# Opening the rotary attention under the last expert tiles of a two-layer decoder, and routing the second token half sooner

## The chip, the cores and the metric

The kernel runs on one NeuronCore of a Trainium2 chip, as one program in Bass. The metric is the device time of an execution in microseconds. Three timed executions of the kernel before gave 628.1, 629.4 and 633.17 us; the median is 629.4 us. A further execution was profiled: 632.81 us, of which the trace spans 631.0 us at a mean granted TensorE clock of 0.915.

The engines are PE (TensorE), DVE (VectorE), ACT (ScalarE), POOL (GpSimd) and SP (SyncE, which here only issues DMAs). Each runs its own list of instructions in order and waits on semaphores.

## The reference

Two decoder layers on x of shape (4, 256, 128), float32, each sublayer as x + f(layernorm(x)):

```python
x = x + scan(ln(x))                    # h = h @ A + x Bm, then W_ctx
x = x + cross0(ln(x), ctx)             # 16 heads of 8, blocks of 128 keys
x = x + moe(ln(x))                     # 8 experts, top 2, F = 512
x = x + rotary(ln(x))                  # 16 heads of 8, no mask, rope on q and k
x = x + box(ln(x), ctx, boxes)         # 16 heads of 64, bias from box geometry
x = x + tanh(ln(x) @ W @ A1 @ A2 + b)

# moe:
probs = softmax(x @ gate_w); top_p, top_i = top_k(probs, 2)
w = top_p / sum(top_p)
h = gelu(einsum('bnd,edf->benf', x, w1)); out = einsum('benf,efd->bend', h, w2)
y = sum over the two chosen experts of w * out

# rotary:
q, k, v = x @ w_q.T, x @ w_k.T, x @ w_v.T     # (b, s, 16, 8)
q, k = rope(q), rope(k)
y = softmax(q k^T / sqrt(8)) v @ w_o.T
```

## The kernel before

The 1024 tokens are 8 tiles of 128 (NT), two halves of 4 tiles each; a half is two batches of 256. Each sublayer is one `nc.Block`, and all engines meet at the end of a block before any goes on. `k.x` holds the residual stream, `k.z` the normalised tokens, `k.zT` their transposes.

**A norm** is split over the engines: DVE does `norm_stats` and `norm_root` (L144 to L163) and two of a half's four tiles of z (L169), ACT the other two (L176), PE transposes all four (`norm_tensor`, L221), and DVE (`norm_zT_vector`, L208, first half) or ACT (`norm_zT_scalar`, L213, second half) copies the result out of PSUM.

**Cross and rotary attention** (`narrow_*`) follow one list, `narrow_plan`: A transposes of the split q and k, S scores for the row maxima, M transposes of the maxima, X scores for the exponent, P times v, T transposes of the output, which DVE mixes (`mix`, L1116 to L1126 for cross). In the cross attention's last batch the plan holds U, L and C too: transposes of the expert sublayer's z for the first half, gate logits, and counts of tokens per expert; `ROUTE_AT` says after which X step. DVE turns them into a slot for each token and expert (`route_pick_vector`, `route_slots_vector`, `route_shares_vector`, `route_owners_vector`), and POOL scatters token rows to `slots` in DRAM with 8 indirect DMAs (L1514). SP then loads the slots back in 4 DMAs (`load_slots`, L1522), in the block of the cross attention for the first half.

**The experts** (`moe_phase`) take each half as 15 tiles of 128 slots, 30 in all. For tile j PE computes `hidden(j)` (4 products against slotT, L1674) and, one step later, `expert(j - 1)` (4 products, L1683). ACT does gelu (L1641), DVE weighs the result out of PSUM (L1599) and copies the weights of tile j + 4 into a ring of 4 (`copy_weights`, L1393), POOL stores each tile's rows to DRAM with an indirect DMA (L1581). The slots are transposed in chunks (`transpose_chunk`, L1664), each chunk one ahead of its use. The second half's norm, logits and counts run among tiles 2 to 6, its 8 scatters stand on POOL ahead of the store of tile 7 (`ROUTED_BY`), and its first chunk is transposed in the step of tile 11. When a half's 15 stores have landed SP loads its rows back (L1571) and DVE adds them to x (`add_half`, L1595): the first half at tile 24 (`HOME_AT`), the second behind tile 29, as the last work of the block.

**The rotary attention opens** with z, the transposes, the projections of q and k (L1239), the rotation on DVE (`rope`, L1734 to L1741) and the split of q and k into bfloat16 parts, high and middle on ACT (L904, L913), rest and low on DVE (L921, L927). Then the plan begins with A (L947). POOL clears the padding of the parts with two memsets first (L869, L870). `keep_warm` (L232) gives PE products whose result nobody reads.

## Time and profile before

| what | value |
|---|---|
| time of three runs | 628.1, 629.4, 633.17 us |
| time and span of the profiled execution | 632.81 us, 631.0 us |
| PE busy | 502.7 us (80%) |
| DVE, ACT, POOL busy | 381.8, 266.3, 130.6 us |
| experts, first `hidden` to last `expert` | 172.57 to 247.51 us |
| first rotary transposes of q and k | 273.05 us |
| mean granted clock | 0.915 |

An engine's share over the whole span says little here: the kernel is a row of sublayers, and each has its own bound. What counts is where PE, which does most of the work, stands idle at the joints, and what it waits for there. In a row of the timeline the two first numbers are the start in microseconds from the span's start and the length; the bracket at the end is the idle time of that engine before the row and the instruction that ended it. PEclk 1.00 is 2.4 GHz, 0.50 is 1.2 GHz.

### The profile page before, as it was taken

The page shows a single profiled execution, that of the slowest core. Times are in us where ns is not written, and L with a number is a line of the kernel's source. Part 1 is how long each engine was busy: PE and PEld are TensorE (multiplying, and loading weights), DVE is VectorE, ACT ScalarE, POOL GpSimd, SP SyncE. Part 2 cuts the span into 40 slices and gives each one's busy share as a digit, 9 for nine tenths or more (in the row PEclk, how much of TensorE's full clock was granted, in tenths as well). Part 3 has the DMA queues.
Part 4 walks back from the last instruction along what each step waited for, and adds up shares of the span by engine and source line. Part 5 has one row for each costly group of instructions (what it writes and reads, how often), then busy time and mean ns, then how long its engine had stood idle before and what let it go on. Part 6 is the DMA issues. An engine that isn't in the chain of part 4 may idle for free. (4 is left out here: it accounts for less than half of the span.)

```text
span 631.0 us, 11681 instructions
## 1 busy us (share of the span) xinstructions
PE 502.7 (80%) x4654; PEld 355.9 (56%) x4658; DVE 381.8 (61%) x849; ACT 266.3 (42%) x371; POOL 130.6 (21%) x134
## 2 busy tenths in 40 slices
PE   4966668887395696447689978799899999999794
PEld 3844425544295696324345455585587668657562
DVE  6375796887565265577768547366626644662644
ACT  3554454667262132145457743363147125323112
POOL 2580000000526545400000025307201500000000
PEclk9998687999699799687789988899999999999999
DMA  9200000410321331660000011005501630360001
GB/s 288 98 0 1 2 0 3 188 80 3 98 83 39 102 100 47 218 114 1 2 1 3 1 34 34 1 2 122 78 1 68 67 33 3 93 73 1 2 1 34
DMA packets 29001, 33.39 MB, mean 53 GB/s; under 512 B 3412, under 2 KB 25588, under 8 KB 28628
## 3 DMA queue, kind: packets, MB, share of 16 engines
q1 hardware_dynamic: 27188, 28.62, 18.3%
q0 software_dynamic: 1472, 3.03, 1.4%
q10 hardware_dynamic: 288, 1.00, 0.5%
q8 instruction: 38, 0.62, 0.4%
q14 instruction: 15, 0.12, 0.1%
HBM read 24.19 MB, written 10.44 MB: 55 GB/s over the span
## 5 line engine op out<-in xcount | busy, mean ns | idle before, releaser
L2187 DVE SCALAR_TENSOR_TENSOR box_e<-ps,box_e 128x512 f32<-128x512 f32 x64 | 41.0, 685 | 44.0 <-PE ps L2057 44.0
L2136 ACT ACTIVATE box_e<-ps 128x1024 f32<-128x1024 f32 x32 | 32.8, 1024 | 60.2 <-PE ps L2041 59.7
L1047 ACT ACTIVATE cross_e<-ps 128x1024 f32<-128x1024 f32 x32 | 32.7, 1022 | 30.6 <-PE ps L971 30.5
L2172 DVE TENSOR_REDUCE box_top<-ps 128x4 f32<-128x1024 f32 x32 | 38.5, 1215 | 10.2 <-PE ps L2025 10.0
L1047 ACT ACTIVATE rotary_e<-ps 128x1024 f32<-128x1024 f32 x32 | 32.8, 1024 | 27.0 <-PE ps L971 26.5
L1142 DVE TENSOR_REDUCE rotary_top<-ps 128x4 f32<-128x1024 f32 x32 | 37.9, 1219 | 6.2 <-PE ps L953 5.6
L1142 DVE TENSOR_REDUCE cross_top<-ps 128x8 f32<-128x1024 f32 x32 | 37.7, 1220 | 5.6 <-PE ps L953 5.1
L2123 ACT ACTIVATE box_factors<-ps 128x512 f32<-128x512 f32 x16 | 9.6, 597 | 74.6 <-PE ps L2076 74.6
L2025 PE MATMUL ps<-box_k,box_q 64*128 64x256 f32 x256 | 36.6, 413 | 2.8 <-DVE box_top L2172 2.5
L2036 PE MATMUL ps<-box_q,box_k 64*128 64x256 f32 x256 | 35.8, 399 | 0.7 <-DVE box_top3T L2176 0.5
L2057 PE MATMUL ps<-box_sums,box_pairs 42*128 42x128 f32 x512 | 35.3, 278 | 0.9 <-DVE box_e L2187 0.9
L1674 PE MATMUL ps<-slot_columns,tile_weights 128*128 128x128 f32 x240 | 34.2, 290 | 0.2 <-issue 0.2
L2057 PEld LDWEIGHTS ps<-box_sums,box_pairs 42*128 42x128 f32 x512 | 31.1, 187 | 5.5 <-issue 5.4
L2025 PEld LDWEIGHTS ps<-box_k,box_q 64*128 64x128 f32 x256 | 23.4, 195 | 17.1 <-issue 7.0
L1683 PE MATMUL ps<-tile_weights,hidden 128*128 128x128 f32 x240 | 32.6, 281 | 0.0
L1641 ACT ACTIVATE hidden<-ps 128x512 f32<-128x512 f32 x30 | 17.9, 597 | 33.5 <-PE ps L1674 33.4
L1674 PEld LDWEIGHTS ps<-slot_columns,tile_weights 128*128 128x128 f32 x240 | 31.6, 206 | 0.5 <-issue 0.4
L1514 POOL DMA_INDIRECT slots<-token_rows,slot_index x8 | 8.0, 1003 | 111.7 <-DVE token_rows L1479 109.6
L2089 PE MATMUL ps<-box_e,box_v 128*64 128x256 f32 x256 | 30.6, 383 | 0.0
L1393 DVE COPY tile_weights<-expert_weights 128x1024 f32 x30 | 21.2, 709 | 15.2 <-issue 9.0
L1683 PEld LDWEIGHTS ps<-tile_weights,hidden 128*128 128x128 f32 x240 | 30.1, 197 | 0.0
L221 PE MATMUL ps<-const,z 128*128 128x128 f32 x48 | 10.7, 358 | 23.5 <-DVE z L169 22.9
(303 smaller groups left out, 1087.1 us busy)
## 6 DMA issues: line engine op xcount, KB each, us to landing
expert_weights<-in_experts SPq DMA_DIRECT2D x1, 4096.0 KB, 13.4
box_pairs<-pair_features SPq DMA_DIRECT2D x64, 64.0 KB
pair_features<-late_box_feat SPq DMA_DIRECT2D x3, 1024.0 KB, 3.9
wide<-in_wide SPq DMA_DIRECT2D x4, 512.0 KB, 5.4
slots<-in_empty_slots SPq DMA_DIRECT2D x2, 975.0 KB, 12.1
late_box_rows<-in_box_rows SPq DMA_DIRECT2D x3, 512.0 KB, 4.9
box_pairs<-size_waves SPq DMA_DIRECT2D x16, 80.0 KB
pair_features<-early_box_feat SPq DMA_DIRECT2D x1, 1024.0 KB, 5.1
```

What stands on the lines that cost most here:

```text
L1047: act.activation(n.e[:, r % 4, :, :].rearrange("p g c -> p (g c)"), k.ps[:, bank:bank + 2, :].rearrange("p a c -> p (a c)"), ACT.Exp, scal ...
L1142: ins = dve.tensor_reduce(out, k.ps[:, bank:bank + 2, :].rearrange("p r (h a c) -> p (r h) a c", h=2, a=kinds), AX_X, ALU.max)
L1393: dve.tensor_copy(m.w[j % WEIGHT_RING][:, :], m.experts[:, bass.ds(column, 2 * F)]).then_inc(m.w_copied, 1)
L1674: mm = pe.matmul(k.ps[:, HIDDEN_BANKS[n], tile(c)], m.w[j % WEIGHT_RING][:, tile(c)], slotT[:, tile(j)], start=True, stop=True)
L1683: mm = pe.matmul(k.ps[:, OUT_BANKS[j % len(OUT_BANKS)], 0:D], h[:, j % len(HIDDEN_BANKS), tile(c)], m.w[j % WEIGHT_RING][:, F + c * D:F + ...
L2025: mm = pe.matmul(k.ps[:, bank + h % 2, j // 2 * S:j // 2 * S + S], q2[r, h // 2, tile(item[2])], k2[r, h // 2, :], start=True, stop=True)
L2036: pe.matmul(k.ps[:, bank + h % 2, j // 2 * S:j // 2 * S + S], k2[r, h // 2, tile(item[2])], q2[r, h // 2, :], start=(j < 2), stop=False, s ...
L2057: mm = pe.matmul(out[:, :, j, :], pairs[at, u % 2, NG4 * item[3] + j, :], sums[at, NG4 * item[3] + j, :], start=True, stop=True)
L2089: mm = pe.matmul(k.ps[DK * side:DK * side + DK, 6 + n % 2, c % 2 * S:c % 2 * S + S], v2[:, b % 2, kb, h, :], e[:, (KB * b + kb) % 3, h, :] ...
L2136: ins_ = act.activation(e[:, (KB * b + item[2]) % 3, 4 * item[3]:4 * item[3] + 4, :].rearrange("p (c a) q -> p a c q", a=2), k.ps[:, bank: ...
L2172: ins_ = dve.tensor_reduce(top[:, t, 4 * item[3]:4 * item[3] + 4].rearrange("p (c a) -> p a c", a=2), k.ps[:, bank:bank + 2, :].rearrange( ...
L2187: ins_ = dve.scalar_tensor_tensor(out=part, in0=k.ps[:, G_BANK + 2 * (n % 2) + r, :] .rearrange("p (h q) -> p h q", h=H), scalar=1e-6, in1 ...
```

## The change

Four things move.

1. **Routing.** In the cross attention's last batch U, L and C stand after X steps 1, 2 and 5 (were 2, 4 and 6), and the two T of batch 2 at steps 5 and 6 (were 1 and 3). POOL scatters 6 of the first half's 8 rows of slots there and 2 in the experts' block; the loads of the slots move to the experts' block too. The second half's norm runs before tile 0, its logits follow `hidden(0)`, its counts `hidden(3)`, its scatters stand ahead of the store of tile 2, and its first two chunks are transposed at tile 15.
2. **Weighing.** `expert_out` is scaled out of PSUM by ACT (`weigh`), not by DVE. `slotT` is a ring of two chunks.
3. **The first half's opening.** `add_half(0)` comes after the weight copy of tile 26, then the rotary statistics, root and z between the copies of tiles 27 to 29. PE transposes z at tile 27 and projects q and k at tile 29 into banks 0 and 2; rotation and split end the experts' block. POOL clears the parts at the block's start.
4. **The second half.** SP loads its results first thing in the rotary block, and DVE adds them and takes their statistics after ("M", 0, 0). The rotary block's own opening is the projection of v into bank 7, in place of norm, projections and 21 products of `keep_warm`.

```diff
-ROUTE_AT = {2: "U", 4: "L", 6: "C"}
+ROUTE_AT = {1: "U", 2: "L", 5: "C"}
+MIX_AT = (5, 6)
...
         if item == ("M", 0, 0):
+            if home:
+                home()
+                norm_stats(dve, k, s, 1)
             norm_root(dve, k, s, 1)
             norm_z_vector(dve, k, s, 1)
...
             sp.dma_start(m.experts[:, :], ins["experts"]).then_inc(m.experts_loaded, 16)
-            load_slots(sp, k, m, 0)
...
-            route_scatter_pool(pool, k, m, 0)
+            route_wait_pool(pool, m, 0)
+            route_scatter_pool(pool, k, m, 0, range(SCATTERS_EARLY))
...
-Z_AFTER, LOGITS_AFTER, COUNTS_AFTER = 2, 4, 6
-ROUTED_BY = 7
-HOME_AT = 24
-SIZES_AT = 19
+SCATTERS_EARLY = 6
+LOGITS_AFTER, COUNTS_AFTER = 0, 3
+ROUTED_BY = 2
+HOME_AT = 22
+SIZES_AT = 14
+TURN_AT = 27
...
         @block.gpsimd
         def _(pool):
+            route_scatter_pool(pool, k, m, 0, range(SCATTERS_EARLY, CHOICES * HT))
             box_cosine_pool(pool, box, 0)
+            narrow_prepare(pool, turned, rotary)
...
-            for j in range(SLOT_TILES):
-                dve.wait_ge(m.expert_ready, j + 1)
-                dve.tensor_scalar(y[:, j, :], k.ps[:, OUT_BANKS[j % len(OUT_BANKS)], 0:D], slot_rows(j)[:, D + 1:D + 2], None,
-                                  ALU.mult).then_inc(weighted, 1)
-                if j + WEIGHT_RING < SLOT_TILES:
-                    copy_weights(dve, m, j + WEIGHT_RING)
+            for j in range(SLOT_TILES - WEIGHT_RING):
+                copy_weights(dve, m, j + WEIGHT_RING)
...
                 elif j == HOME_AT:
-                    add_half(0)
+                    add_half(dve, k, turn, 0)
                 elif j == HOME_AT + 1:
-                    norm_stats(dve, k, norm_sems(k, "rotary"), 0)
+                    norm_stats(dve, k, rotary, 0)
                 elif j == HOME_AT + 2:
-                    norm_root(dve, k, norm_sems(k, "rotary"), 0)
-            add_half(1)
+                    norm_root(dve, k, rotary, 0)
+                elif j == HOME_AT + 3:
+                    norm_z_vector(dve, k, rotary, 0)
+            norm_zT_vector(dve, k, rotary, ROUTE_BANK)
+            dve.wait_ge(rotary.proj_ready, 1)
+            rotary_turn_vector(dve, k, turned, rotary, ROUTE_BANK, 0, "q")
+            dve.wait_ge(rotary.proj_ready, 2)
+            rotary_turn_vector(dve, k, turned, rotary, CHUNK_BANK, 0, "k")
+            for which in "qk":
+                split_vector_rest(dve, turned, rotary, which, 0)
+            for which in "qk":
+                split_vector_low(dve, turned, rotary, which, 0)
...
+            def weigh(j):
+                act.wait_ge(m.expert_ready, j + 1)
+                act.activation(y[:, j, :], k.ps[:, OUT_BANKS[j % len(OUT_BANKS)], 0:D], ACT.Copy,
+                               scale=slot_rows(j)[:, D + 1:D + 2]).then_inc(weighted, 1)
...
+                if j >= 1:
+                    weigh(j - 1)
...
+                elif j == TURN_AT - 1:
+                    norm_z_scalar(act, k, rotary, 0)
...
+            norm_tensor(pe, k, s, 1, ROUTE_BANK)
             transpose_chunk(0)
             transpose_chunk(1)
             for j in range(SLOT_TILES + 1):
+                if j == HALF_TILES:
+                    transpose_chunk(len(CHUNKS))
+                    transpose_chunk(len(CHUNKS) + 1)
+                    expert(j - 1)
...
+                    elif j == TURN_AT:
+                        norm_tensor(pe, k, rotary, 0, ROUTE_BANK)
+                    elif j == TURN_AT + 2:
+                        wait_zT(pe, rotary, 0)
+                        project_half(pe, k, rotary, ROUTE_BANK, k.zT, k.w["wq1"], 0)
+                        project_half(pe, k, rotary, CHUNK_BANK, k.zT, k.w["wk1"], 0)
...
+            load_half(sp, k, turn, 1)
             load_ahead(sp, k, ahead, ins)
...
-            norm_tensor(pe, k, s, 0)
-            keep_warm(pe, k, 3)
-            wait_zT(pe, s, 0)
-            project_half(pe, k, s, 2, k.zT, W["wq1"], 0)
-            project_half(pe, k, s, 4, k.zT, W["wk1"], 0)
-            project_half(pe, k, s, 0, k.zT, W["wv1"], 0)
-            keep_warm(pe, k, 18)
+            project_half(pe, k, s, VALUES_BANK, k.zT, W["wv1"], 0)
```

How the order moves, at three places. The first is PE in the experts, where the second half's slots come in (`slot_rows_late` holds them; ring numbers of the weights stand in the names). Before, in the steps of tiles 11 and 12:

```order
L1683 MATMUL ps<-tile_weights_1,hidden 128x128 x4
L1674 MATMUL ps<-slot_columns,tile_weights_3 128x128 x4
L1664 MATMUL ps<-const,slot_rows_late 128x128
L1683 MATMUL ps<-tile_weights_2,hidden 128x128 x4
L1674 MATMUL ps<-slot_columns,tile_weights_0 128x128 x4
L1683 MATMUL ps<-tile_weights_3,hidden 128x128 x4
```

and with the change, in the steps of tiles 14 to 16:

```order
L1733 MATMUL ps<-tile_weights_1,hidden 128x128 x4
L1714 MATMUL ps<-const,slot_rows_late 128x128 x3
L1733 MATMUL ps<-tile_weights_2,hidden 128x128 x4
L1724 MATMUL ps<-slot_columns,tile_weights_3 128x128 x4
L1724 MATMUL ps<-slot_columns,tile_weights_0 128x128 x4
L1714 MATMUL ps<-const,slot_rows_late 128x128 x4
L1733 MATMUL ps<-tile_weights_3,hidden 128x128 x4
```

The first transpose of the second half stood behind `hidden(11)` and ahead of 4 tiles of the first half that needed nothing of it; now it stands behind `hidden(14)` and `expert(13)`, and takes the second chunk with it.

The second place is DVE behind the weight copy of tile 26 (ring place 2). With the change it reads:

```order
L1405 COPY tile_weights_2<-expert_weights 128x1024
L1554 TENSOR_TENSOR x<-x,token_out 128x512 x2
L1404 TENSOR_LOAD weight_column
L1404 ISA x2
L1405 ISA
L1405 COPY tile_weights_3<-expert_weights 128x1024
L144 BN_STATS stats<-x 128x6 x4
L147 BN_AGGR mv<-stats 128x2 x4
```

and further down, with the copy of tile 29 between:

```order
L1405 COPY tile_weights_1<-expert_weights 128x1024
L169 TENSOR_SCALAR z<-x,mv,rstd 128x128 x2
L208 COPY zT<-ps 128x512
L1774 TENSOR_TENSOR z<-ps,const 128x512
L1777 TENSOR_TENSOR z<-ps,const 128x256 x2
L1781 TENSOR_TENSOR rotary_full<-z 128x512
L1774 TENSOR_TENSOR z<-ps,const 128x512
L1777 TENSOR_TENSOR z<-ps,const 128x256 x2
L1781 TENSOR_TENSOR rotary_full<-z 128x512
```

Before, the two adds of the first half stood there as well, and statistics and root behind them, but z, its transposes and the rotation belonged to the next block, behind the adds of the second half. The copies of tiles 27 to 29 now stand behind the adds, the statistics and the root.

The third place is SP from the cross attention (`in_experts`) on. Before:

```order
L1260 DMA expert_weights<-in_experts 128x8192
L1522 DMA cross_full<-slots_0 128x130
L1522 DMA cross_full<-slots_0 128x2x130
L1522 DMA cross_full<-slots_0 128x4x130
L1522 DMA cross_full<-slots_0 128x8x130
L1253 UNCONDITIONAL_BRANCH
L1561 UNCONDITIONAL_BRANCH
L524 DMA pair_features<-early_box_feat 128x2x1024
L1522 DMA slot_rows_late<-slots_1 128x130
```

and with the change:

```order
L1272 DMA expert_weights<-in_experts 128x8192
L1265 UNCONDITIONAL_BRANCH
L1595 UNCONDITIONAL_BRANCH
L1536 DMA cross_full<-slots_0 128x130
L1536 DMA cross_full<-slots_0 128x2x130
L1536 DMA cross_full<-slots_0 128x4x130
L1536 DMA cross_full<-slots_0 128x8x130
L524 DMA pair_features<-early_box_feat 128x2x1024
```

The loads of the first half's slots were ahead of the meeting of the engines at the cross attention's end (the branch in the middle) and are now behind it, and the store of the box pairs stands behind them. POOL's 8 scatters ahead of that meeting are 6 now, and the other 2 are its first work in the experts.

## Rows read from the trace of the kernel before

**Rows 1.** Windows of core 0; columns: window, length, busy PE, PEld, DVE, ACT, POOL, clock, DMA.
```profile
165.00:170.80 5.80, 0.00 (x0) 0.00 (x0) 0.75 (x2) 0.00 (x0) 1.87 (x2) 0.50 0.26 69
...
198.40:209.80 11.40, 0.00 (x0) 0.00 (x0) 0.41 (x1) 0.55 (x1) 8.65 (x10) 0.71 0.19 56
209.80:213.30 3.50, 3.47 (x17) 3.50 (x18) 0.88 (x2) 0.28 (x1) 1.12 (x2) 0.50 0.99 273
213.30:247.60 34.30, 34.21 (x304) 33.98 (x303) 22.51 (x56) 12.49 (x22) 16.59 (x17) 1.00 0.23 72
...
273.05:282.20 9.15, 3.29 (x48) 2.31 (x49) 6.92 (x11) 3.22 (x3) 0.00 (x0) 0.79 0.64 123
282.20:294.20 12.00, 10.34 (x86) 6.90 (x88) 7.04 (x19) 5.52 (x7) 0.00 (x0) 0.59 0.02 4
```

**Rows 2.** Timeline, cross attention's end and the experts' start (start, us, engine, work, idle).
```profile
157.02 1.19 POOL L1514 DMA_INDIRECT slots<-token_rows,slot_index  x1 [109.59 <-DVE token_rows L1479]
157.32 0.26 DVE L1116 TENSOR_TENSOR cross_mix_tmp<-ps,cross_block_weights 128x16 f32<-128x16 f32 x2 [0.55 <-PE ps L1003]
...
159.61 0.26 DVE L1116 TENSOR_TENSOR cross_mix_tmp<-ps,cross_block_weights 128x16 f32<-128x16 f32 x2
...
165.06 0.69 DVE L1219 TENSOR_TENSOR x<-x,ps 128x512 f32<-128x512 f32 x1
...
168.53 1.87 SPq L1522 DMA_DIRECT2D cross_full<-slots  x4
...
170.84 0.45 PE L1664 MATMUL ps<-const,cross_full 128*128 128x128 f32 x1 [5.89 <-PEq L1253]
...
172.57 3.54 PE L1674 MATMUL ps<-slot_columns,tile_weights 128*128 128x128 f32 x16
...
176.12 0.61 DVE L169 TENSOR_SCALAR z<-x,mv,rstd 128x128 f32<-128x128 f32 x2
```

**Rows 3.** Timeline, the second half's routing and the gap in the experts.
```profile
193.49 0.16 DVE L1479 TENSOR_TENSOR token_rows_late<-moe_odds,moe_share 128x4 f32<-128x4 f32 x1
...
197.51 1.42 POOL L1514 DMA_INDIRECT slots<-token_rows_late,slot_index  x1 [0.30 <-issue]
...
205.55 0.96 POOL L1514 DMA_INDIRECT slots<-token_rows_late,slot_index  x1 [0.30 <-issue]
...
207.94 1.87 SPq L1522 DMA_DIRECT2D slot_rows_late<-slots  x4
...
209.83 0.45 PE L1664 MATMUL ps<-const,slot_rows_late 128*128 128x128 f32 x1 [11.51 <-DMA slot_rows_late<-slots]
```

**Rows 4.** Timeline, two expert tiles in steady state.
```profile
236.77 0.60 ACT L1641 ACTIVATE hidden<-ps 128x512 f32<-128x512 f32 x1 [1.19 <-PE ps L1674]
...
238.56 0.60 ACT L1641 ACTIVATE hidden<-ps 128x512 f32<-128x512 f32 x1 [1.19 <-PE ps L1674]
```

**Rows 5.** Timeline, DVE during the last expert tiles: statistics and root.
```profile
243.64 0.87 DVE L144 BATCH_NORM_STATS2 stats<-x 128x6 f32<-128x128 f32 x4
...
247.38 0.16 DVE L163 SCALAR_TENSOR_TENSOR shift<-mv,rstd 128x4 f32<-128x4 f32 x1
```

**Rows 6.** Timeline, from the last expert tile to the first rotary transposes.
```profile
245.50 2.01 PE L1683 MATMUL ps<-tile_weights,hidden 128*128 128x128 f32 x16
...
256.75 1.42 DVE L1595 TENSOR_TENSOR x<-x,token_out 128x512 f32<-128x512 f32 x2 [8.30 <-DMA token_out<-expert_rows]
...
258.68 1.80 POOL L869 MEMSET rotary_q_parts<- 128x2048 bf16 x1 [6.99 <-POOLq L1545]
...
258.72 1.91 DVE L169 TENSOR_SCALAR z<-x,mv,rstd 128x128 f32<-128x128 f32 x2 [0.55 <-PEq L1545]
...
264.83 0.69 DVE L1734 TENSOR_TENSOR z<-ps,const 128x512 f32<-128x512 f32 x1 [1.17 <-PE ps L1239]
...
273.05 0.62 PE L947 MATMUL ps<-identb,rotary_q_parts 128*128 128x128 bf16 x8 [2.64 <-ACT rotary_v L1766]
```

**Rows 7.** Timeline, PE at the second half's transposes inside the rotary attention.
```profile
285.70 1.09 PE L221 MATMUL ps<-const,z 128*128 128x128 f32 x4 [1.17 <-DVE z L169]
```

More of the change, by code:

```diff
@@ L1510, in route_scatter_pool @@
     pool.wait_ge(m.slots_ready, i + 1)
-    for c in range(CHOICES):
-        for t in range(HT):
-            n = c * HT + t
-            pool.indirect_dma_start(k.slots[i], bass.IndirectOffsetOnAxis(m.slot[:, i, n:n + 1].bitcast(U32), 0),
-                                    m.rows[i][:, c, t, :], None).then_inc(m.scattered[i], 16)
+def route_scatter_pool(pool, k, m, i, which):
+    for n in which:
+        pool.indirect_dma_start(k.slots[i], bass.IndirectOffsetOnAxis(m.slot[:, i, n:n + 1].bitcast(U32), 0),
+                                m.rows[i][:, n // HT, n % HT, :], None).then_inc(m.scattered[i], 16)
 def load_slots(sp, k, m, i):
@@ L1524, in load_slots, with add_half, load_half, moe_phase @@
           .then_inc(m.slots_loaded[i][n], 16)
-Z_AFTER, LOGITS_AFTER, COUNTS_AFTER = 2, 4, 6
-ROUTED_BY = 7
-HOME_AT = 24
-SIZES_AT = 19
-def moe_phase(nc, k, ins, box, m):
+SCATTERS_EARLY = 6
[4 more added lines that the diff above has]
+TURN_AT = 27
+def add_half(dve, k, turn, i):
+    step = Steps(dve, k)
+    dve.wait_ge(turn.out_loaded[i], 16 * CHOICES)
+    of = slice(HT * i, HT * i + HT)
+    for c in range(CHOICES):
+        step(dve.tensor_tensor(k.x[:, of, :], k.x[:, of, :], turn.back[:, c, :, :], ALU.add))
+def load_half(sp, k, turn, i):
+    sp.wait_ge(turn.out_stored[i], 16 * HALF_TILES)
+    for c in range(CHOICES):
+        first = c * T + i * (T // 2)
+        sp.dma_start(turn.back[:, c, :, :], k.expert_out[first:first + T // 2, :].rearrange("(t p) d -> p t d", p=P))\
+          .then_inc(turn.out_loaded[i], 16)
+def moe_phase(nc, k, ins, box, m, turn):
     s = norm_sems(k, "moe")
@@ L1542, in moe_phase @@
     weighted = k.sem("moe_weighted")
-    out_stored = [k.sem(f"moe_out_stored_{i}") for i in range(2)]
-    out_loaded = [k.sem(f"moe_out_loaded_{i}") for i in range(2)]
+    turned, rotary = turn.n, turn.s
     with ExitStack() as ctx:
@@ new lines, in _, with rotary_turn_vector @@
+                if j >= 1 and j != HALF_TILES:
+                    expert(j - 1)
+def rotary_turn_vector(dve, k, n, s, bank, i, which):
+    step = Steps(dve, k)
+    src = k.ps[:, bank, :].rearrange("p (b c) -> p b c", b=2)
+    pairs = k.ps[:, bank, :].rearrange("p (b c two) -> p b c two", b=2, two=2)
+    by_cos = n.att[:, 0:4, :].rearrange("p t c -> p (t c)")
+    by_sin = n.att[:, 4:8, :].rearrange("p t c -> p (t c)")
+    sin = k.const[:, CONST_AT["sin"]].rearrange("p (c two) -> p c two", two=2)
+    dve.tensor_tensor(by_cos.rearrange("p (b c) -> p b c", b=2), src,
+                      k.const[:, CONST_AT["cos"]].unsqueeze(1).broadcast_to([P, 2, KB * P]), ALU.mult)
+    for even in range(2):
+        ins = dve.tensor_tensor(by_sin.rearrange("p (b c two) -> p b c two", b=2, two=2)[:, :, :, even],
+                                pairs[:, :, :, 1 - even],
+                                sin[:, :, even].unsqueeze(1).broadcast_to([P, 2, KB * P // 2]), ALU.mult)
+    step(ins)
+    dve.tensor_tensor(n.full[which][:, 4 * i:4 * i + 4, :].rearrange("p t c -> p (t c)"), by_cos, by_sin,
+                      ALU.add).then_inc(s.full_ready[which], 1)
+    dve.wait_ge(s.full_ready[which], i + 1)
@@ new lines, in rotary_ahead, with sb @@
+def rotary_ahead(nc, k, ctx):
+    def sb(name, shape):
+        return ctx.enter_context(nc.sbuf_tensor(name, shape, F32, side="right"))
+    turn = Parts()
+    turn.parts = sb("rotary_parts", [P, NT * H * SEG])
+    turn.full = sb("rotary_full", [P, 2 * T])
+    turn.back = sb("token_out", [P, CHOICES, HT, D])
+    turn.n = narrow_inputs(k, turn.parts, turn.full)
+    turn.s = narrow_sems(k, "rotary", 1)
+    turn.out_stored = [k.sem(f"moe_out_stored_{i}") for i in range(2)]
+    turn.out_loaded = [k.sem(f"moe_out_loaded_{i}") for i in range(2)]
+    return turn
@@ L1709, in rotary_phase @@
+VALUES_BANK = 7
+def rotary_phase(nc, k, ins, ahead, turn):
+    s = turn.s
     W = k.w
     with ExitStack() as ctx:
-        n = narrow_buffers(nc, k, ctx, "rotary", 1)
+        n = narrow_buffers(nc, k, ctx, "rotary", 1, turn.parts, turn.full)
         n.gaps = False
```

170 lines of the change are left out of this document (69 added, 101 removed).

## The prediction

> **What bounds the kernel now.** I read first the page's slices of busy time, which put PE's empty places around 170, 205 and 255 us; then the windows of those stretches; then the timeline inside each, for what ended the idle time of PE. The chain of waits on the page follows back only the last few microseconds and says nothing of this place.
>
> In steady state the experts are PE's: PE is busy for 34.21 of 34.30 us at full clock [rows 1], and a tile takes 238.56 - 236.77 = 1.79 us, while ACT waits 1.19 us of that for PE [rows 4]. Three joints leave PE idle. At the cross attention's end PE does nothing for 5.8 us [rows 1], and the next block starts at 170.84: the sum into x ended at 165.06 + 0.69 = 165.75, but SP was still issuing loads until 168.53 + 1.87 = 170.40 [rows 2]. In the middle of the experts PE waits 11.51 us for the second half's first slots [rows 3]: its transpose stands in the step of tile 11, and the data comes 16 us after the shares are ready at 193.65, since 8 scatters stand one behind the other on POOL, the last from 205.55. Behind it 3.50 us of products run at clock 0.50 [rows 1]. Between the last expert product, 247.51, and the first rotary transposes, 273.05, lie 25.5 us in which PE only serves a chain: stores and loads of the second half until the adds at 256.75, the meeting, z, projections, rotation, split [rows 6].
>
> **The change part by part.** The sum is made against the profiled execution, 632.81 us.
>
> *Opening of the experts, +4.8.* The meeting no longer waits for SP, but for the sum into x. The mixes of batch 2 go behind the routing on DVE, so four mixes stand in a row at its end; one takes 159.61 - 157.32 = 2.3 us [rows 2]. Before, two of them filled DVE's waits. I estimate the sum into x 1.5 us later; bounds 0 (PE frees its waits as well) and 3. With 0.55 us from the adds' end at 258.17 to the next block's first DVE work, at 258.72 [rows 6], the blocks meet at 165.75 + 1.5 + 0.55 = 167.8, not 170.8. But now the second half's norm comes ahead of `hidden(0)`: from 170.8 DVE needed until 176.12 + 0.61 = 176.73 for z, 5.9 us [rows 2], so z would be there at 173.7. POOL clears the parts just then, with two memsets that stood elsewhere: beside such a memset of 1.80 us two z tiles took 1.91 [rows 6], alone 0.61 [rows 2]; +1.3, bounds 0 and 3. From z on, about 0.7 us for the rest of the transposes and ACT's copy, and the 172.57 - 170.84 = 1.7 us from the first slot transposes to `hidden(0)` [rows 2]: 177.4, against 172.57. The last 2 scatters and SP's loads behind the meeting (0.96 + 0.30 = 1.26 us a scatter [rows 3], and 4 to 5 us from the last one to the transposes) end at about 174, under the norm.
>
> *The experts, -7.3.* The wait of 11.5 us goes, and with it half of the 3.50 us at half clock, 1.75: -13.3. The scatters must be done: in steps of 1.79 us, `hidden(15)` comes about 32 us after `hidden(0)`. The shares came 193.65 - 172.57 = 21.1 us after it; the counts stand three tiles sooner, -5.4, and the picks no longer alternate with tiles, some 3 more by estimate: 13. 8 scatters are 10.1 us, and from the last one to the transposes it was 209.83 - 205.55 = 4.3 us [rows 3]. That is 27, with 5 to spare. What replaces the wait: the exchange of two chunks through one bank, 0.5; the projections of q and k inside the stage, as many PE records as two of the steps of 0.9, 1.8; and a **new wait of 3.6 us at tile 27**. PE gets from the end of `expert(22)` to the transposes of z in 7 steps of 0.9, 6.3 us. DVE in that time has to do the copy of tile 26, two adds (1.42 us [rows 6]), statistics and root (247.54 - 243.64 = 3.9 us less an interposed weighing, 3.6 [rows 5]), z at 0.6, and the copies of tiles 27 to 29, 1.06 us each with the load of their column (estimated from the 1.79 us that a tile leaves): 9.9 us. Bounds 0 and 5. -13.3 + 0.5 + 1.8 + 3.6 = -7.4; an own norm goes and another comes. I take -7.3.
>
> The weighing moves from DVE to ACT, and I cost it at nothing: gelu takes 0.60 of 1.79 us [rows 4], and even a second 0.60 fits in the 1.19 us of wait. PE waits for it only three tiles later.
>
> *From the last expert product to the rotary transposes, 25.5 to 8.3: -17.2.* q is projected 2.7 us ahead of the last product. From there to the transposes it was 273.05 - 264.83 = 8.2 us [rows 6], DVE's rotation and the split in turn with ACT; ACT has two weighings in its way, +0.5; then the meeting 0.5, and the projection of v, 8 records, 1.8 at half clock. -2.7 + 8.7 + 0.5 + 1.8 = 8.3.
>
> *Inside the attention, +2.7.* The adds and statistics of the second half, 1.42 + 0.87 + 0.4 us, which were hidden or ahead, now stand on DVE before root and z, and PE waited for that z already (1.17 us at 285.70 [rows 7]). Bounds 0 and 2.7. The data is there: SP's load is issued at the meeting, 10 us earlier.
>
> *Clock, +1.9.* `keep_warm` is gone. Before, the window from 273.05 had clock 0.79 and the next 0.59 [rows 1]; now PE idles some 7 us, and the window at 198.40 shows what it finds after such a stand: the next one ran at 0.50. So the first transposes and scores run at 1.2 GHz, some 2 us of full-clock work twice as long. Bounds 0, as the scores then wait for DVE anyway, and 4. The Trainium skill, "TensorE: Matmul & The Clock Gate", part 1, says that the engine drops to 1.2 GHz when it has been idle and climbs again only with sustained work; by it alone nothing of the 1.9 us would be hidden, and the trace agrees in that 0.50 follows the idle window.
>
> Sum: 4.8 - 7.3 - 17.2 + 2.7 + 1.9 = -15.1 us, 617.7 against 632.81. The median of the runs is 3.4 us below the profiled execution, so the time is 629.4 - 15.1 = 614.3, **614 us**.
>
> **The rivals.** One per cent, about what a measurement of this kernel can tell from no change, is 6.3 us.
>
> *POOL's queue is too slow (14%).* Its 8 scatters now run beside DVE's weight copies, and the one at 197.51 that did so took 1.42 us, the later 0.96 [rows 3]. At 1.72 us from one to the next all scatters take 3.7 us more: still in time. But the 13 stores of the first half behind them take 6.0 more, 9.7 together. At 1.26 us they end 13 + 10.1 + 16.4 = 39.5 us after `hidden(0)`, and the rows are back some 6 us later; the adds come at about 50, since 23 and a half tiles take (74.9 - 13.3) / 30 = 2.05 us each with all that stands between them, and a copy follows. That is 5 to spare, so the rows would come 5 us late, with three weight copies queued behind the adds on DVE and PE behind those: 614 + 5 = 619. The Trainium skill, "SBUF — State Buffer", the box on DVE blocking DMA in "SBUF: two separate sides", says that a copy of this kind on DVE locks GpSimd out while it writes descriptors. By that rule every such DMA meets a copy here, and the trace agrees at 1.42 against 0.96 us.
>
> *ACT becomes the bound (7%).* Were gelu and weighing in series with PE after all, a tile would take 0.35 to 0.44 us more, 30 of them some 11 us: 625. Against it stands ACT's 1.19 us of wait.
>
> *Half clock through the experts (4%), the case of a slower kernel.* A tile at 1.2 GHz takes 1.79 us more. PE had 1.00 for 34 us without a pause. Now ACT's two table loads for the odds fall into tiles 3 to 5, DVE's new wait at tile 27, and the routing ahead of tile 4. If these pauses kept the clock down, the gain of 15.1 us would be gone from the ninth tile at half clock on; with 18 tiles it is 629.4 - 15.1 + 32 = 646 us. Before, the stretch with the same pauses and table loads came back to full clock each time, so I give it little.
>
> *The pauses close better than I think (15%).* DVE has no wait at tile 27 (-3.6), the memsets miss the norm (-1.3), the clock is up (-1.9): 614 - 6.8 = 607.
>
> **How the numbers follow.** 60% for the forecast, whose own range is 610 to 618 (the bounds of the mixes, the wait at tile 27 and the clock do not add up all at once); 15% for 607, 14% for 619, 7% for 625, 4% for 646. The range that leaves out no more than 2 in 10 is 606 to 620. Faster by over 1% are the first three cases, 89%; within 1% the fourth, 7%; slower 4%.
>
> **What the profile after should show.** No wait of PE over 1 us at the first transposes of `slot_rows_late`, and clock 1.00 behind them. The engines meet at the cross attention's end some 3 us sooner, but `hidden(0)` comes later than 172.57 by 3 to 6 us. First to last expert product 66 to 70 us, not 74.9. A wait of PE for DVE's z at tile 27, 2 to 5 us. From the last expert product to the rotary transposes 7 to 10 us, not 25.5. Clock near 0.5 at them. The box attention unchanged. I would be wrong if POOL's stores of the first half end behind tile 22, if ACT's wait for PE in a tile falls to nothing, or if the rotary attention from its first transposes on takes over 6 us longer than before.

## The result, and the profile after

The changed kernel takes **626.8 us** (median of 9 runs, 623.4 to 628.1), the one before 629.4 us in the same comparison: a ratio of 0.9934, 95% interval 0.9916 to 0.9952. The forecast was 614 us, its range 606 to 620; the gain is real, but a sixth of the one forecast. The profiled executions differ by more, 632.81 against 627.0 us, since the one of before lay 3.4 us above its median and the one of after 0.2 above its own. So 9.3 us are missing in the trace (5.8 where 15.1 were expected), and the rest, 3.2 us, is the distance of before's profiled execution from its median, which the prediction carried over to the changed kernel as if it were a constant.

To place the 9.3 us, both traces are cut at the same events, the first of which is the cast of the first half's targets (`route_targets_vector`, right behind the first half's z in both). "Forecast" is the prediction's own term, times are in us.

| stretch | before | after | moved | forecast |
|---|---|---|---|---|
| start to the cast | 142.96 | 142.43 | -0.5 | 0 |
| cast to the end of the sum into x | 22.79 | 27.56 | +4.8 | +1.5 |
| end of that sum to `hidden(0)` | 6.82 | 12.75 | +5.9 | +3.3 |
| `hidden(0)` to the end of the last `expert` | 74.94 | 73.30 | -1.6 | -7.3 |
| from there to the first rotary transposes | 25.54 | 8.02 | -17.5 | -17.2 |
| from there to the end | 357.95 | 361.15 | +3.2 | +4.6 |
| sum | 631.0 | 625.2 | -5.8 | -15.1 |

The timeline of the changed kernel shows the first loss where the cross attention ends (columns as in [rows 2]):

```profile
155.98 0.39 PE L977 MATMUL ps<-cross_q,cross_k 64*128 64x256 bf16 x4 [3.25 <-DVE z L1135]
...
156.64 1.02 ACT L1056 ACTIVATE cross_e<-ps 128x1024 f32<-128x1024 f32 x1 [3.85 <-PE ps L980]
...
159.44 3.65 PE L1012 MATMUL ps<-const,cross_oT 128*128 128x128 f32 x16 [0.79 <-ACT cross_oT L1049]
...
161.48 0.26 DVE L1125 TENSOR_TENSOR cross_mix_tmp<-ps,cross_block_weights 128x16 f32<-128x16 f32 x2 [3.32 <-PE ps L1012]
...
169.30 0.69 DVE L1231 TENSOR_TENSOR x<-x,ps 128x512 f32<-128x512 f32 x1 [0.20 <-PE ps L1221]
```

PE waits 3.25 us for DVE's z, since the last batch's work needs the bank that a mix of batch 2 frees, and that mix now stands behind the routing. ACT waits behind PE. So the 16 products of the last transposes start 17.0 us behind the cast instead of 13.2, and they run at half clock: 3.65 us, where the trace of before has 1.94:

```profile
156.17 1.94 PE L1003 MATMUL ps<-const,cross_oT 128*128 128x128 f32 x16 [0.81 <-ACT cross_oT L1040]
```

DVE waits 3.32 us for them. The sum into x starts at 169.30 instead of 165.06 [rows 2].

The second loss is the norm at the experts' opening:

```profile
172.57 0.38 DVE L147 BATCH_NORM_AGGREGATE mv<-stats 128x2 f32<-128x6 f32 x4
172.99 3.00 DVE L157 TENSOR_SCALAR var<-mv 128x4 f32<-128x4 f32 x1
173.15 1.06 POOL L403 TENSOR_SCALAR early_box_feat<-early_box_feat 128x1024 f32<-128x1024 f32 x1
174.13 1.83 POOL L873 MEMSET rotary_parts<- 128x2048 bf16 x1
174.48 1.87 SPq L1536 DMA_DIRECT2D cross_full<-slots  x4
176.01 1.80 POOL L874 MEMSET rotary_parts<- 128x2048 bf16 x1
176.02 1.82 DVE L158 TENSOR_SCALAR rstd<-var 128x4 int32<-128x4 int32 x1
...
180.24 1.16 PE L221 MATMUL ps<-const,z 128*128 128x128 f32 x4 [11.04 <-DVE z L169]
```

`var` and `rstd` are operations on 128x4 numbers. They take 3.00 and 1.82 us beside POOL's cosine and its two memsets, and end just as the memsets do, `var` with the first and `rstd` with the second. SP's loads of the slots were issued at 174.48 and are not what PE waits for: it waits 11.04 us for z. And that z finds PE at half clock (windows, columns as in [rows 1]; the second row is 10 us from `hidden(0)` on, the last one from the wait at tile 27 on):

```profile
171.00:182.70 11.70, 1.82 (x7) 1.34 (x8) 8.96 (x24) 1.64 (x4) 6.43 (x5) 0.50 0.61 182
182.74:192.74 10.00, 10.00 (x51) 10.00 (x51) 3.23 (x15) 5.22 (x8) 0.94 (x1) 0.53 0.01 5
192.00:219.00 27.00, 25.28 (x227) 24.85 (x227) 12.79 (x31) 16.61 (x33) 17.71 (x17) 1.00 0.28 80
246.50:256.00 9.50, 9.47 (x68) 9.20 (x68) 3.46 (x7) 2.30 (x5) 2.10 (x3) 0.82 0.05 16
```

In the 10 us behind `hidden(0)` the mean clock is 0.53, though PE is busy all the time; before the change it was 0.83 in the same stretch:

```profile
172.57:182.57 10.00, 10.00 (x77) 10.00 (x77) 6.12 (x27) 7.16 (x12) 1.96 (x3) 0.83 0.41 150
```

The gap in the middle of the experts is gone. PE's first transposes of the second half's slots meet their data, with a wait of 0.51 us for ACT where there were 11.51 us [rows 3], and the clock is 1.00 on both sides:

```profile
216.98 0.27 PE L1714 MATMUL ps<-const,slot_rows_late 128*128 128x128 f32 x1
...
217.76 0.44 PE L1714 MATMUL ps<-const,slot_rows_late 128*128 128x128 f32 x2 [0.51 <-ACT slot_columns L1666]
```

The third loss stands at tile 27:

```profile
237.03 1.41 DVE L1554 TENSOR_TENSOR x<-x,token_out 128x512 f32<-128x512 f32 x2
...
238.31 0.60 ACT L1686 ACTIVATE hidden<-ps 128x512 f32<-128x512 f32 x1 [0.53 <-PE ps L1724]
...
239.18 0.69 DVE L1405 COPY tile_weights<-expert_weights 128x1024 f32 x1 [0.75 <-PE ps L1733]
...
239.79 0.86 DVE L144 BATCH_NORM_STATS2 stats<-x 128x6 f32<-128x128 f32 x4
...
241.83 0.69 DVE L1405 COPY tile_weights<-expert_weights 128x1024 f32 x1 [0.76 <-DVE mv L147]
...
245.53 0.69 DVE L1405 COPY tile_weights<-expert_weights 128x1024 f32 x1 [0.75 <-DVE shift L163]
...
246.13 0.60 DVE L169 TENSOR_SCALAR z<-x,mv,rstd 128x128 f32<-128x128 f32 x2
...
246.53 1.16 PE L221 MATMUL ps<-const,z 128*128 128x128 f32 x4 [4.68 <-DVE z L169]
...
247.48 1.92 PE L1733 MATMUL ps<-tile_weights,hidden 128*128 128x128 f32 x8
```

PE waits 4.68 us for z and runs 2 to 3 us at half clock afterwards (`expert(26)` 1.92 us, where 1.06 is usual). The gelu row, with 0.53 us of wait, is what the weighing left of ACT's 1.19 us [rows 4]. The turn to the rotary attention is as forecast: first rotary transposes 8.0 us behind the last expert product, at half clock for the most part (3.43 us for 32). The second half's norm costs PE 3.93 us of wait for the second half's z, against 1.17 us [rows 7]:

```profile
262.21 2.04 PE L1251 MATMUL ps<-weights,zT 128*128 128x128 f32 x8 [6.18 <-PEq L1576]
...
264.05 3.43 PE L956 MATMUL ps<-identb,rotary_parts 128*128 128x128 bf16 x32
...
268.59 0.57 PEld L962 LDWEIGHTS ps<-rotary_k,rotary_q 64*128 64x128 bf16 x12 [1.29 <-ACT rotary_q L1038]
...
280.90 1.08 PE L221 MATMUL ps<-const,z 128*128 128x128 f32 x4 [3.93 <-DVE z L169]
```

### The profile page after: what moved, and what is told of

Its sections match the earlier page's. It is cut to its first block and busy times, and to the rows that moved or that the text cites. A ratio compares the mean times of both kernels' runs of the same rounds, so it can differ in the third digit from the quotient of the medians.

```text
span 625.2 us, 11647 instructions
## 1 busy us (share of the span) xinstructions
PE 501.4 (80%) x4634; PEld 355.1 (57%) x4637; DVE 375.5 (60%) x819; ACT 276.8 (44%) x401; POOL 132.8 (21%) x134
## 5 line engine op out<-in xcount | busy, mean ns | idle before, releaser
L1056 ACT ACTIVATE rotary_e<-ps 128x1024 f32<-128x1024 f32 x32 | 32.8, 1024 | 26.7 <-PE ps L980 26.1
L221 PE MATMUL ps<-const,z 128*128 128x128 f32 x48 | 11.6, 380 | 29.1 <-DVE z L169 28.6
L221 PEld LDWEIGHTS ps<-const,z 128*128 128x128 f32 x48 | 7.7, 183 | 32.6 <-DVE z L169 22.7
## 6 DMA issues: line engine op xcount, KB each, us to landing
expert_weights<-in_experts SPq DMA_DIRECT2D x1, 4096.0 KB, 13.5
slots<-in_empty_slots SPq DMA_DIRECT2D x2, 975.0 KB, 12.4
```

The lines of the kernel that those rows point to most:

```text
L1056: act.activation(n.e[:, r % 4, :, :].rearrange("p g c -> p (g c)"), k.ps[:, bank:bank + 2, :].rearrange("p a c -> p (a c)"), ACT.Exp, scal ...
```

## The experiments

e1 to e4 ran on one chip, e5 to e8 on a second, e9 to e12 on a third, each set beside the kernel before; across the sets only the ratios can be compared. As the executions of one kernel lie 1 to 10 us apart, the readings rest on stretches between events in one trace of each kernel. A place is counted from the cast, and a stretch of tiles from the start of one ACT gelu to the start of a later one: "tiles 0 to 11" is gelu 0 to gelu 11.

**The two losses at the opening.** Theory: POOL's clearing holds DVE off, and the new order at the cross attention's end costs 4 us. Two kernels undo one each, a third both.

```
# e1: POOL, in moe_phase
-            narrow_prepare(pool, turned, rotary)
             for j in range(SLOT_TILES):
+                if j == CLEAR_AT:                  # 16
+                    narrow_prepare(pool, turned, rotary)
# e2: the last batch's plan as before, the mixes of batch 2 at steps 1 and 3 too
-ROUTE_AT = {1: "U", 2: "L", 5: "C"}
+ROUTE_AT = {2: "U", 4: "L", 6: "C"}
-            if b == B - 1 and kinds == 2 and n in MIX_AT: ...
# e3: both
```

> The changed kernel, but POOL clears the parts of q and k at tile 16 of the experts instead of at their opening. Theory A, DVE was held off by the two memsets: its var and rstd, 3.00 and 1.82 us in the changed kernel, fall to the usual 0.17 us each, hidden(0) starts some 4.5 us sooner (178 instead of 182.7 us), the time falls by 4 to 5 us, to 622 to 623. Rival B, DVE was held off by POOL's last two scatters or by the loads of the slots (DMA share 0.61 in that stretch): var or rstd stay at 1 us or more each and the time moves by less than 2 us. Both: the clock stays at 0.50 for some 9 us behind hidden(0).

> The changed kernel, but the cross attention's last batch has the old order of mixes and routing (mixes of batch 2 at steps 1 and 3, routing at 2, 4 and 6); all else as changed. Theory A, the new order cost 4.2 us at the sum into x, since PE waits for the bank that a late mix frees: the sum ends at 165.8 instead of 170.0, hidden(0) comes 4 us sooner though the scatters come 3 us later, the time is 622 to 623. Rival B, the experts need the early routing: the last scatter and the loads of slots then end behind z, hidden(0) comes at most 1 us sooner, the time stays at 626 to 627.

> Both edits, the clearing at tile 16 and the old order in the cross attention's last batch. Theory A: the two gains add up, 8 to 9 us, hidden(0) at 174 to 175 us, time 617 to 619. Rival B, behind them stands a next limit, the loads of the slots after the last two scatters: hidden(0) at 176 to 178, time 620 to 622.

| kernel | us | ratio (95%) | sum into x ends | to `hidden(0)` | `hidden(0)` to last `expert` | end |
|---|---|---|---|---|---|---|
| before | 631.4 | 1 | 22.79 | 6.82 | 74.94 | 488.04 |
| changed | (626.8) | | 27.56 | 12.75 | 73.30 | 482.77 |
| e1 | 622.3 | 0.984 (0.977 to 0.992) | 27.87 | 9.35 | 73.25 | 479.57 |
| e2 | 621.5 | 0.985 (0.977 to 0.992) | 22.92 | 13.07 | 73.12 | 479.26 |
| e3 | 618.5 | 0.979 (0.971 to 0.986) | 22.79 | 9.79 | 73.48 | 474.26 |

Both theories hold. The clearing costs 3.3 us, the order of the last batch 4.8, and in e3 both come back, 8.5 us at the end of the trace. e2 moves routing and mixes together; that it is the mix's bank is read from PE's wait for DVE, and no kernel moved one of the two alone. The rival of e2, that the experts need the early routing, falls: with the norm ahead of `hidden(0)` the slots are there in time even from the later scatters. Two of e1's numbers missed: `var` still took 1.25 us, not 0.17, beside the cosine that POOL had kept, and so `hidden(0)` came 3.1 us sooner, not 4.5. Its trace:

```profile
172.90 1.25 DVE L157 TENSOR_SCALAR var<-mv 128x4 f32<-128x4 f32 x1
173.05 1.06 POOL L403 TENSOR_SCALAR early_box_feat<-early_box_feat 128x1024 f32<-128x1024 f32 x1
...
174.18 0.17 DVE L158 TENSOR_SCALAR rstd<-var 128x4 int32<-128x4 int32 x1
```

The cosine was tried by itself:

```
# e7: e3, and on POOL
-            box_cosine_pool(pool, box, 0)
             for j in range(SLOT_TILES):
+                if j == 1:
+                    box_cosine_pool(pool, box, 0)
```

> e3_both, and POOL's last other operation at the opening, the cosine of 128x1024 elements (1.05 us), moved behind the store of tile 0. Theory A, the var of 1.24 us in e3_both is the rest of the hold-up: it falls to 0.17 us, hidden(0) comes 1.1 us sooner after the sum into x. Rival B, it is the DMAs that hold it: var stays at 1.2 us. Either way the time moves by about 1 us, which only the trace shows.

```profile
166.95 0.96 POOL L1525 DMA_INDIRECT slots<-token_rows,slot_index  x1 [2.53 <-POOLq L1262]
...
168.21 0.96 POOL L1525 DMA_INDIRECT slots<-token_rows,slot_index  x1 [0.30 <-issue]
168.62 0.38 DVE L147 BATCH_NORM_AGGREGATE mv<-stats 128x2 f32<-128x6 f32 x4
169.04 0.17 DVE L157 TENSOR_SCALAR var<-mv 128x4 f32<-128x4 f32 x1
169.24 0.17 DVE L158 TENSOR_SCALAR rstd<-var 128x4 int32<-128x4 int32 x1
```

With POOL's last scatters (166.95 and 168.21) and nothing else beside it, `var` takes 0.17 us, and `hidden(0)` comes 8.6 us behind the sum instead of 9.8. So it was POOL's operations on SBUF, not its scatters. The loads fall too: in e3 SP issues them from 170.67, and the root's operations beside them take 0.16 us each, as ever. The median, 619.0 us, shows nothing of the 1.1 us: of these, 0.5 are left at the last expert product.

**The clock.** Products of no use keep PE at work while it waits.

```
# e4: the changed kernel
+            keep_warm(pe, k, 22)                   # ahead of the norm at the opening
             norm_tensor(pe, k, s, 1, ROUTE_BANK)
+                        keep_warm(pe, k, 8, ROUTE_BANK)   # ahead of the one at tile 27
# e6: e3, behind the last expert product
+            keep_warm(pe, k, 16, HIDDEN_BANKS[0])
```

> The changed kernel with products of no use on PE while it waits: 22 of 512 columns ahead of the norm's transposes at the opening, 8 ahead of those at tile 27. Theory A, the clock: the stretch behind hidden(0), 9.3 us at 0.50, runs at 1.00, and the one behind tile 27, 9.5 us at 0.82, too; that gives back 4.6 and up to 1.7 us, the time is 621 to 623. Rival B, the cold stretch is covered, since DVE's copies and ACT's gelus set the pace of the first tiles: under 2 us, 625 to 627. Should the 22 products end after z, hidden(0) would come later than 182.7 by what they overrun.

> e3_both, and 16 products of no use on PE behind the last expert product, where it waits 6.2 us for the meeting. Theory A, the half clock at the projection of v and the rotary transposes costs: v takes 1.0 instead of 2.0 us, the 32 transposes 2.4 instead of 3.6, the first scores come 1 to 2 us sooner, time 617. Rival B, the scores wait for ACT's copies of q and k anyway (1.12 us of wait there in e3_both), so what PE wins becomes wait: under 0.5 us in the chain behind it.

```profile
182.02:192.02 10.00, 10.00 (x65) 10.00 (x65) 3.61 (x16) 5.81 (x10) 1.44 (x2) 0.70 0.05 19
243.00:252.00 9.00, 7.70 (x68) 7.58 (x68) 4.22 (x9) 3.24 (x8) 1.91 (x2) 1.00 0.06 22
```

In the trace of e4, clock 0.70 takes the place of 0.53 at the opening (the products ended 2.8 us ahead of z) and 1.00 that of 0.82 at tile 27. Tiles 0 to 11 take 1.5 us less and tiles 26 to 29 take 1.5 less; from `hidden(0)` to the last expert product it is 70.23 instead of 73.30 us. The median of 10 runs is 626.4 us (621.1 to 630.0), ratio 0.9915: outside the 621 to 623 that theory A gave and inside the rival's 625 to 627. The trace shows the gain at its places and the median does not confirm it; this run alone settles nothing. In e6 PE's 2.04 us for v become 1.13 (its 32 transposes only 3.31 instead of 3.62, not 2.4), and the first scores come 11.6 us behind the last expert product instead of 12.8: 1.2 us, at the low end of theory A, in which the scores' own wait of 1.12 us stays as it was. Its median is 617.2 us, too near to e3's to tell. But the other traces take much from this reading. Here are v and the transposes in e6, in e7, which has no such products, and in e8, which has them:

```profile
253.86 1.13 PE L1248 MATMUL ps<-weights,zT 128*128 128x128 f32 x8 [2.73 <-PEq L1574]
254.82 3.31 PE L953 MATMUL ps<-identb,rotary_parts 128*128 128x128 bf16 x32
```

```profile
254.52 2.05 PE L1248 MATMUL ps<-weights,zT 128*128 128x128 f32 x8 [6.18 <-PEq L1575]
256.36 2.41 PE L953 MATMUL ps<-identb,rotary_parts 128*128 128x128 bf16 x32
```

```profile
252.55 2.05 PE L1248 MATMUL ps<-weights,zT 128*128 128x128 f32 x8 [2.73 <-PEq L1575]
254.39 2.60 PE L953 MATMUL ps<-identb,rotary_parts 128*128 128x128 bf16 x32
```

e7 has its first scores at 11.6 us as well, since its clock rose in the middle of the transposes. In the other seven traces without the products, the changed kernel's two among them, the scores come at 12.4 to 12.8 us; in the five with them at 11.6, 11.8, 10.2, 10.2 and 11.8 (e6, e8, e9, e10, e11), and in e8 and e11 v ran at half clock in spite of them. So they help here, by 0.6 to 2.5 us against those seven, but one trace of each kernel does not give the size.

**The wait at tile 27.** DVE's adds one tile sooner, and statistics, root and z closed up.

```
# e5: e3, and
-HOME_AT = 22
+HOME_AT = 21
                     add_half(dve, k, turn, 0)
-                elif j == HOME_AT + 1:
                     norm_stats(dve, k, rotary, 0)
-                elif j == HOME_AT + 2:             # root; z at + 3
+                elif j == HOME_AT + 1:             # root; z at + 2
# e8: e5, e6 and e7 together.   e10: e8 with HOME_AT = 22
```

> e3_both, and in the experts DVE adds the first half's results one tile sooner (tile 21), with the statistics directly behind them, root at tile 22 and z at 23 instead of 25. Theory A, PE's wait at tile 27 (4.9 us in e3_both) and the half clock behind it (1.5 us) come from DVE doing its work in turn with weight copies that wait for PE: z is 4 us sooner, the wait falls below 1 us, tiles 26 to 29 take 6 us less than the 13.6 us of e3_both, the time is 612 to 614. Rival B, the stores and the load of the first half are not done by then (they landed some 1.8 us ahead of the adds): DVE waits, hidden(26) is late, and at most 2 us are won.

> The edits of e5_home_sooner, e6_warm_turn and e7_cosine_later together. Theory A: 6, 1.5 and 1 us add up on e3_both, 610 to 612 us. Rival B: only the first of them counts, 613 to 614; or none does, 617 to 619.

> e8_all, but the adds with their statistics at tile 22, root at 23, z at 24 (one tile later than e8_all). Theory A, at tile 21 the adds wait for the load and hold up hidden(26) by some 2 us; at 22 they do not, and z is still sooner than in the changed kernel: tiles 25 to 29 take 10 to 11.6 us (11.6 in e8_all), time 612 to 613. Rival B, one tile later costs what the wait cost: the same time or 1 us more.

| kernel | us | ratio (95%) | tiles 25 to 29 | `hidden(0)` to last `expert` |
|---|---|---|---|---|
| e3 | 618.5 | 0.979 (0.971 to 0.986) | 15.4 | 73.48 |
| e5 | 615.4 | 0.974 (0.968 to 0.980) | 10.6 | 69.47 |
| e8 | 613.1 | 0.968 (0.962 to 0.975) | 11.6 | 69.92 |
| e10 | 615.8 | 0.975 (0.970 to 0.979) | 13.5 | 72.18 |

The truth of e5 lies between the two theories. The wait for z is gone, and tiles 26 to 29 take 7.7 us instead of 13.6, the 6 us less that theory A gave. But tile 26 now comes 1.0 us late behind the adds; so from tile 25 on it is 4.9 us, and 4.0 up to the last expert product, as tiles 0 to 11 took 0.8 us longer in this execution. What is left is two waits of PE for weight copies that stand behind adds and root, 0.79 us ahead of tile 26 and 1.69 ahead of tile 27:

```profile
222.18 5.22 DVE L1402 COPY tile_weights<-expert_weights 128x1024 f32 x3 [0.86 <-PE ps L1731]
...
227.32 1.41 DVE L1552 TENSOR_TENSOR x<-x,token_out 128x512 f32<-128x512 f32 x2
...
231.59 1.13 PE L1722 MATMUL ps<-slot_columns,tile_weights 128*128 128x128 f32 x8 [0.79 <-issue]
...
235.30 1.13 PE L1722 MATMUL ps<-slot_columns,tile_weights 128*128 128x128 f32 x8 [1.69 <-issue]
236.27 0.60 PE L221 MATMUL ps<-const,z 128*128 128x128 f32 x4
```

The adds did not stand idle for their load, as rival B and later e10's expectation had it. They follow the weight copies without a gap, and of these three took 5.22 us, 2.3 for each of the first two, beside POOL's two memsets, which from tile 16 of POOL's list fall just here (222.14 to 226.26). The load had landed at 227.18, next to the adds at 227.32; in e8 it had landed 1.1 us ahead of them. So in e8 the clearing at tile 16 costs the adds up to 1.1 us, by estimate from these times; a kernel with the clearing elsewhere in the experts was not run.

At tile 22 (e10) tile 26 is in time and PE waits 3.16 us for z: theory A falls, and by the traces the earlier tile is better, by 1.9 us from tile 25 to 29:

```profile
239.55 1.12 PE L221 MATMUL ps<-const,z 128*128 128x128 f32 x4 [3.16 <-DVE z L169]
```

The intervals of e8 and e10 overlap. e8's median is 5.4 us below e3's and in the range of its rival, by which only the first edit counts. In the trace it ends no sooner than e5 (470.81 against 469.93 us behind the cast), though that execution was the slowest of its four; whether the two small edits add anything here stays open.

**A better opening.** Two more kernels on e8.

```
# e9:  + keep_warm(pe, k, 26) ahead of norm_tensor at the opening
# e11: SCATTERS_EARLY 6 -> 8; norm_tensor behind hidden(0), LOGITS_AFTER 0 -> 1
```

> e8_all, and 26 products of no use on PE ahead of the norm's transposes at the experts' opening, where it waits 7 us for z. Theory A, the clock: the first tiles, at 0.50 to 0.69 there, run at 1.00 and gelu 11 comes 23.9 instead of 25.4 us behind gelu 0 (that much e4_warm gave in its trace), the time is 611 to 612. Rival B, e4_warm's median of 626.4 against 626.8 us for the changed kernel says that such products give nothing over many runs: 613 as e8_all.

> e8_all, but all 8 scatters of the first half stand inside the cross attention, as before the change, and the second half's norm stands behind hidden(0) on PE and ACT, its logits behind hidden(1). Theory A, with the clearing gone hidden(0) waits for two things that end together, z and the slots that come 1.2 us behind it: both moves together bring hidden(0) to 29.5 to 30.5 us behind the cast of the targets (32.05 in e8_all, 29.61 before the change), 1 to 2 us of time, 611 to 612. Rival B, the later logits push the second half's scatters behind tile 15: a new wait at the transposes of slot_rows_late of over 1 us, 613 or more.

> The changed kernel once more, unchanged, beside the others on this chip: 0.993 of the kernel before as at first, 5 to 6 us less in the trace from the cast of the targets to the end, where the medians show 2 to 4. Theory A, the 5.3 us are the change's own and the rest is scatter of what lies ahead of that cast: ratio 0.990 to 0.994. Rival B, the first measurement missed some: 0.985 to 0.989.

| kernel, one chip | us | ratio (95%) | cast to `hidden(0)` | gelu 0 to gelu 11 | end |
|---|---|---|---|---|---|
| before | 630.1 | 1 | | | |
| changed, again (e12) | 627.1 | 0.9933 (0.990 to 0.996) | 43.30 | 25.8 | 483.81 |
| e9 | 611.8 | 0.969 (0.965 to 0.974) | 33.83 | 21.8 | 467.35 |
| e11 | 613.3 | 0.971 (0.967 to 0.976) | 29.51 | 23.9 | 469.27 |

Here the clock shows itself. e9's 26 products run until after z is there, so `hidden(0)` comes 1.8 us later than in e8 (32.05); but the 10 us behind it have clock 1.00, tiles 0 to 11 take 21.8 instead of 25.4 us. At the last expert product 1.9 us of that are left. The end comes 3.5 us sooner than e8's, 470.81, but the other 1.6 lie behind the experts, where the two kernels are the same.

```profile
175.58:185.58 10.00, 10.00 (x95) 9.99 (x94) 6.96 (x25) 8.14 (x13) 3.26 (x3) 1.00 0.25 96
```

e11 brings `hidden(0)` to 29.5 us as forecast, and its rival, a wait for `slot_rows_late`, does not appear; the gain at the end of the trace, 1.5 us against e8, is within theory A, though the median, 613.3, is not below e8's from the other chip. The ratios do not tell e9 and e8 apart, 0.969 and 0.968: the effect on the clock is shown, the gain in time is not. e12 gives the first ratio again, 0.9933; from the cast to the end it is 4.2 us below the kernel before, not the 5 to 6 that were expected. Its sum into x ended 3.0 us later than in the first trace of the same kernel, for a reason of its own (last section). The best kernels, e8, e9 and e11, are 2.9 to 3.2% faster than the one before, and e9 lies 15 us below the changed kernel on the same chip.

## Why the prediction was wrong

**The mixes at the cross attention's end: +1.5 forecast, +4.8 measured.** The step that failed is "before, two of them filled DVE's waits", priced by DVE's work alone. The mix frees a bank that PE needs for the next batch's group; so its place is one on PE's path, and the delay came with a wait of PE, one of ACT and half clock behind them (3.8 us later at the last transposes, 1.7 us more in them). The bounds, 0 to 3, took DVE's time for the whole. e2 and e3 show the 4.8 us. The engines met at the cross attention's end not 3 us sooner than before, but at nearly the same time, 170.9 against 170.8.

**The norm at the opening: +3.3 forecast, +5.9 measured.** The meeting did come from the sum into x and no longer from SP, and statistics, root, transposes took what was forecast: without the contention, in e7, the stretch is 8.6 us, and the forecast without that term was 8.8. The term for the memsets, +1.3 with bounds 0 and 3, was mis-sized: it is 4.2 to 4.5 us, 3.3 for the memsets (e3) and 1.2 for the cosine (e7). The cosine was no part of the term, though it stood at this place before the change too. I priced it by a z tile of 1.91 us beside a memset [rows 6], as the excess of one operation; but the root is a row of small ones, and the first two of them lasted as long as the three operations of POOL beside them. The Trainium skill, "SBUF — State Buffer", section "SBUF: two separate sides", says that VectorE in a 2-port mode and GpSimd share a pair of ports, that whichever starts first has it for the whole instruction, and that the other blocks fully. The trace agrees that a whole operation is waited for: 3.00 us for `var`, to the end of the first memset, 1.82 for `rstd`, to the end of the second. It does not agree in who goes first: `var` started 0.16 us ahead of the cosine and still ended behind both. In which mode the two ran, no run shows. I had drawn on that section for the scatters alone, where less of it showed (the 8 scatters of the second half took 10.8 us, where 10.1 were forecast, the 13 stores behind them 19.1, where 16.4 were).

**The experts: -7.3 forecast, -1.6 measured.** By the gelus, tile 11 to 12 lost 13.5 us (forecast 13.3), the exchange of chunks cost 0.7 (0.5), the projections 1.8 (1.8). Two terms failed. *The opening's half clock* is missing from the sum: tiles 0 to 11 took 26.2 instead of 23.8 us, +2.4, since PE came to them after 11 us of wait and ran at 0.53; e9 gives 3.6 us back at this place. I counted the half clock behind the gap that the change takes away, but none behind the new wait at the opening. *The wait at tile 27* was forecast at 3.6 us, and tiles 26 to 29 took 7.0 us longer. The wait itself is 4.68: the weight copies cost DVE 1.45 us each, 0.75 of it idle ahead of the copy, not 1.06. Behind it come the half clock, 1.5 us by e4, and the transposes, some 0.9, of which the sum had neither.

**The turn to the rotary attention: -17.2 forecast, -17.5 measured**, and the way there as described: 8.0 us, clock near half. **Inside the attention +3.2** against +2.7 +1.9: the adds and statistics cost 2.8, as forecast, and the stretch ahead of them 1.4, which I put to the clock; 1.0 us came back later.

**Weighing on ACT at nothing** held: the gelus follow each other at 1.79 us. Of the rivals, ACT as a bound did not come, and the slow POOL queue came in part: the first half's stores ended 46.5 us behind `hidden(0)`, where the forecast had 39.5 and the rival 49.2, but the adds came late as well, at 54.3 instead of 50, and found data that had landed 1.8 us ahead. In e5, with the adds a tile sooner, that margin is down to 0.1. None of the prediction's three signs of being wrong appeared; the rival of the half clock was seen in kind, but for 10 us and not for 18 tiles, and I had let it stand as an all-or-nothing case instead of a term.

So the joints in the middle and at the turn were right to 0.3 us, and what failed is what the change pushed into the third, the opening: 5.9 us too late (3.3 by the mixes, 2.6 by the norm) and 2.4 too cold, with 3.4 at tile 27. Less the 2.4 us by which the other stretches came out better than forecast, these make the 9.3. My range of 606 to 620 took the bounds of the mixes, the wait at tile 27 and the clock as not adding up at once; mixes, memsets and wait all ran beyond their expected values in the same direction, the first two beyond their bounds.

## What to carry to other kernels

When a step is moved behind another on one engine, ask which bank or buffer it frees and who writes there next; its price is the other engine's wait, not its own length. Keep POOL's work on SBUF away from stretches where DVE runs a chain of short operations on the critical path, since each of them can last as long as the instruction of POOL's beside it. The same clearing cost PE next to nothing beside tiles in steady state, in e3, where three weight copies of DVE took 4.98 us beside it and PE waited for none of them (from `hidden(0)` to the last expert product 73.5 us, 73.1 in e2); but in e8, where DVE's adds stand right behind those copies, it held the adds up. And count the clock with each wait of PE that a change makes, not only with those that it removes: 7 to 11 us of wait here cost a further 2.4 to 3.6 us. Products of no use gave that back where they ran right up to the data, but half of it went again, as `hidden(0)` came 1.8 us later for them.
